# Position attention: the second row sum taken from the projection's bank and twice the input, softmax maxima and inverse sums held in PSUM

**Profiler page.** The page is one execution under the profiler, slowest core; times in us unless marked ns, Lnnn a source line. Parts: engine busy times, 40 slices in busy tenths (PEclk is TensorE's granted clock), DMA queues, the critical chain, the costliest instruction groups (busy, mean ns, idle before and its releaser), DMA issues. The chain is left out here.

```text
span 3397.9 us, 47645 instructions
## 1 busy us (share of the span) xinstructions
PE 2832.1 (83%) x16804; PEld 1853.0 (55%) x16836; DVE 2536.9 (75%) x5371; ACT 1354.9 (40%) x2077; POOL 1441.3 (42%) x1568
## 2 busy tenths in 40 slices
PE   5888888769999999999946777524899999999992
PEld 2445444424444444444324554422798999989992
DVE  4888888768888888888629999948666666666663
ACT  2445444226666666666733444210212122121223
POOL 0223332302433432343348788613445455455534
PEclk8999999869999999999967777655999999999996
DMA  2222232274554444545021222131333343333226
GB/s 84 99 100 99 100 112 99 84 153 81 96 102 77 91 99 72 102 96 88 23 72 50 83 68 75 51 90 34 70 70 57 59 73 69 60 57 71 48 32 212
DMA packets 205408, 276.63 MB, mean 81 GB/s; under 512 B 39441, under 2 KB 162834, under 8 KB 201746
## 3 DMA queue, kind: packets, MB, share of 16 engines
q1 hardware_dynamic: 174450, 230.96, 26.3%
q0 software_dynamic: 30720, 42.62, 8.3%
HBM read 164.11 MB, written 109.40 MB: 80 GB/s over the span
## 5 line engine op out<-in xcount | busy, mean ns | idle before, releaser
L990 ACT ACTIVATE b_pt<-b_s 128x1024 f32<-128x1024 f32 (+3 forms) x768 | 603.6, 810 | 347.3 <-PE b_s L938 272.5
L1016 DVE TENSOR_REDUCE b_cmax<-b_ring 128x1 f32<-128x512 f32 (+2 forms) x704 | 464.7, 686 | 74.2 <-PE b_ring L895 54.5
L2213 ACT ACTIVATE e_hid<-e_h 128x512 f32<-128x512 f32 x320 | 191.7, 599 | 755.2 <-PE e_h L2171 720.2
L895 PE MATMUL b_ring<-b_aug_k,b_aug_q 108*128 108x512 bf16 (+3 forms) x1536 | 454.7, 337 | 44.2 <-DMA b_aug_k<-d_split 24.3
L2130 POOL DMA_INDIRECT d_rows_all<-e_out,e_row x160 | 265.3, 1658 | 288.4 <-DVE e_out L2275 251.8
L938 PE MATMUL b_s<-b_aug_q,b_aug_k 111*128 111x512 bf16 (+3 forms) x1280 | 383.3, 318 | 1.1 <-ACT b_pt L990 0.9
L2185 PE MATMUL e_o<-e_w_high,e_hid_high 128*128 128x256 f32 x1280 | 362.6, 283 | 0.0
L2185 PE MATMUL e_o<-e_w_low,e_hid_high 128*128 128x256 f32 x1280 | 362.2, 283 | 0.0
L2185 PE MATMUL e_o<-e_w_high,e_hid_low 128*128 128x256 f32 x1280 | 359.3, 281 | 0.0
L1124 POOL TENSOR_SCALAR_AFFINE_SELECT b_pt<-b_pt 128x512 f32<-128x512 f32 x256 | 162.5, 635 | 437.2 <-ACT b_pt L990 437.2
L1013 DVE CUSTOM_DVE_ANT_0 b_ring<-b_ring,b_mask_f 128x384 f32<-128x384 f32 (+1 forms) x512 | 314.6, 636 | 31.4 <-PE b_ring L895 25.4
(11 more groups left out here) (243 smaller groups left out, 5709.9 us busy)
## 6 DMA issues: line engine op xcount, KB each, us to landing
d_split<-a_parts SPq DMA_DIRECT2D x64, 384.0 KB, 2.6
b_aug_q<-d_split SPq DMA_DIRECT2D x192, 128.0 KB, 4.2
b_aug_k<-d_split SPq DMA_DIRECT2D x192, 128.0 KB, 6.8
d_v<-a_vs SPq DMA_DIRECT2D x8, 2048.0 KB, 6.3
b_v<-d_v SPq DMA_DIRECT2D x16, 1024.0 KB, 10.6
e_w_full<-in_w SPq DMA_DIRECT2D x16, 1024.0 KB, 5.4
a_xt<-in_xT SPq DMA_DIRECT2D x8, 1024.0 KB, 7.2
a_xs<-in_x SPq DMA_DIRECT2D x8, 1024.0 KB, 5.4
```

What stands on the lines that cost most here:

```text
L895: mm = pe.matmul(own, q[0:SCORE_ROWS, hd, t * P:t * P + P], k[0:SCORE_ROWS, hd, 512 * kc:512 * kc + n_keys], start=n_keys > P, stop=not di ...
L990: act.activation(pt[:, k % 3, 2 * pair:2 * pair + 2, 0:n], s_bank[pair][:, :, 0:n], ACT.Exp).then_inc(exp_done.sem, 1)
L1016: dve.tensor_reduce(cmax[:, g, h0:h0 + heads, t, kc], by_head, AX.X, ALU.max).then_inc(ring_read.sem, 1)
L2213: act.activation(hid[:, n % HID, :], h_bank[n % H_BANKS][:, :], ACT.Gelu).then_inc(gelu_done.sem, 1)
```

**Timings so far.**

| what | value |
|---|---|
| median of three runs | 3391.18 us (3389.6 to 3391.18) |
| the profiled execution's own time | 3399.7 us |
| span of its trace | 3397.9 us |
| busy over the span: PE, DVE, ACT, POOL | 2832.1, 2536.9, 1354.9, 1441.3 us |
| busy in one turn (1925 to 1980 us): PE, DVE, ACT, POOL | 40.13, 52.70, 23.56, 44.73 us |

**Task.**

```python
# S = 8 (the batch axis), B = 1024 positions, H = 256
ln1 = _ln(hidden_states, ln1_weight, ln1_bias)
qkv = (ln1 @ qkv_weight.T).reshape(S, B, N_KV, (Q_PER_KV + 2) * HEAD_DIM)
scores = jnp.einsum('sbhd,tbhd->bhst', q, k) / jnp.sqrt(jnp.float32(HEAD_DIM))
attn = jax.nn.softmax(jnp.where(causal[None, None], scores, NEG), axis=-1)
attn_out = jnp.einsum('bhst,tbhd->sbhd', attn, v).reshape(S, B, H)
hidden_after_attn = hidden_states + attn_out @ proj_weight.T          # "ha"
...
return hidden_after_attn + moe.reshape(S, B, H)

# the caller: the layer norm's input is x + hidden_after_attn + moe
x = _layernorm(x + _L1_ffn_ref(x, ...), axis=-1)                      # x + ha is "rr"
```

**Modification.** The sum for the last layer norm is no longer made from `ha`, which the instruction before has just written to SBUF, and the input; it is made from the projection's PSUM bank and twice the input. The drain between the two sums falls away, and the bank is released behind the second sum instead of the first. The store of `rr` now waits for the release of the last bank. The tiles of the softmax maxima (`mx`) and inverse sums (`rs`) move from SBUF to the eighth PSUM bank; the instructions that write and read them stay as they were.

```diff
-        mx = sb("mx", [P, N * R, KV])
-        rs = sb("rs", [P, N * R, KV])
+        small_bank = bank("small")
+        mx = small_bank[:, 0:N * R * KV].rearrange("p (a g) -> p a g", g=KV)
+        rs = small_bank[:, 256:256 + N * R * KV].rearrange("p (a g) -> p a g", g=KV)
...
-        rr_done = sig("rr_done", 1)
...
             def store_sum(j):
-                sp.wait_ge(rr_done.sem, rr_done.at(j))
+                sp.wait_ge(p_read.sem, p_read.at(j, NP2 - 1))
...
                 dve.tensor_tensor(ha[:, hp, :], p_bank[p % 2][:, :].rearrange("p (t d) -> p t d", t=2),
-                                  x_back[:, hp, :], ALU.add).then_inc(p_read.sem, 1)
-                dve.drain()
-                ins = dve.tensor_tensor(rr[:, hp, :], ha[:, hp, :], x_back[:, hp, :], ALU.add)
-                if p == NP2 - 1:
-                    ins.then_inc(rr_done.sem, 1)
+                                  x_back[:, hp, :], ALU.add)
+                dve.scalar_tensor_tensor(rr[:, hp, :], x_back[:, hp, :], 2.0,
+                                         p_bank[p % 2][:, :].rearrange("p (t d) -> p t d", t=2), ALU.mult,
+                                         ALU.add).then_inc(p_read.sem, 1)
```

**Outcome.** The kernel now needs 0.55% less time.

| | before | after |
|---|---|---|
| median of five runs | 3390.29 us (3387.39 to 3391.18) | 3371.17 us (3367.56 to 3374.98) |
| ratio, with its 95% interval | | 0.9945 [0.9931, 0.996] |
| the profiled execution's span | 3397.9 us | 3368.4 us |
| position attention, from the front moments of the second 128 positions to the start of the last second moments | 459.16 us | 437.13 us |

The change makes the kernel 0.55% faster, 18.6 us by the ratio, between 13.6 and 23.4.

What follows compares the result with a forecast made beforehand. The prediction took VectorE to bound the stage, busy 52.70 of 55 us in a middle turn. Shedding 31 us, less 6 at GpSimd's unit 7 and 2 at the bank release, gave -23 us: 3368 us, between 3361 and 3377.

Steps and rivals of the forecast that it cites:

- That a PSUM operand ends the collision: VectorE's second row sum falls from 1384 to 680 ns, 22.5 us in all; small subtraction to about 0.4 us, 6.5 in all.
- The risk that the prediction named: Fused operation with a PSUM operand still collides: second sums stay 1.4 us, about 3396 us; chance of slower 0.03.
- That GpSimd gains too: In a middle turn, GpSimd's units 3 to 7 win back 1.4 us when the collisions with VectorE end.
- What VectorE sheds: In position attention: second sums 22.5 us, small subtractions 6.5, large ones about 2; some 31 us together.
- What does not reach the end: Of VectorE's 31 us, 6 are lost ahead of score sum 7 and about 2 to the later bank release.
- the later release of the projection's banks: Bank released 0.7 us later, TensorE's product for pair 2 close behind: about 2 us lost, mostly after the last turn.
- GpSimd's unit 7: Before score sum 7, a middle turn can gain only about 2.8 of 3.7 us shed; 6 us lost over six turns.
- the sum, 23 us: The kernel's whole forecast gain: -31 + 6 + 2 = -23 us, 0.7%.

**Why the prediction was right, and which term it had too small.**

The prediction was 3368 us, between 3361 and 3377; measured were 3371.17 us. The main cause of the gain is as forecast: in the kernel before, VectorE's second row sum (`rr`) and its subtraction of the softmax maximum read two SBUF tiles each while GpSimd multiplied in SBUF, and they took 1384 and 1227 ns on average; with one operand in PSUM they take 677 and 421 ns. With the second sum alone changed, the attention stage is 14.0 us shorter, with the maxima and inverse sums alone 8.8 us, with both 22.0 us (459.16 to 437.13). The whole kernel is 18.6 us faster by the ratio 0.9945 [0.9931, 0.996].

**That a PSUM operand ends the collision: right, and it is the operand.** The risk that the prediction named was that the fused operation collides with a PSUM operand too, as the plain sum did without one. It falls: all 32 of them took 673 to 679 ns. (The time given for that case, about 3396 us, is not what its terms add up to: eight waits of 1.5 us less the 8.5 us of the subtractions are 3.5 us, which gives about 3395.) When the second sum was written as the same fused operation but on two SBUF tiles, it took 1384 ns as before, and the kernel's ratio was 1.0 [0.999, 1.0009], so the operation is not the cause. That the second sum read a tile just written, behind a drain, is not the cause either, and the trace of before shows it. Here are two second sums of one turn with GpSimd's instructions beside them, first next to work on tiles of 128x8, then next to the large products:

```profile
1933.58 1.67 POOL L1653 TENSOR_TENSOR c_rstd<-c_var,c_neg_half 128x8 f32<-128x8 f32 x1
1933.86 0.69 DVE L1612 TENSOR_TENSOR c_rr<-c_ha,c_x_back 128x512 f32<-128x512 f32 x1
```

```profile
1938.39 1.56 POOL L1307 TENSOR_TENSOR c_prod<-c_qkv 128x640 f32<-128x640 f32 x1
1938.86 1.64 DVE L1612 TENSOR_TENSOR c_rr<-c_ha,c_x_back 128x512 f32<-128x512 f32 x1
```

```profile
1939.90 1.99 POOL L1307 TENSOR_TENSOR c_prod<-c_qkv 128x640 f32<-128x640 f32 x1
```

Of the 32 second sums, ten ran beside no large product of GpSimd, the first of each middle turn and the four behind the last turn, and took 0.69 us, with the same drain and the same two SBUF tiles. The other 22 began while such a product ran and took 1.19 to 2.39 us, and each ended 0.55 us after that product's end, whatever the moment it began. GpSimd pays in turn: its two products on 128x640 take 1.56 and 1.99 us here, and 1.56 and 1.55 us after the change. The Trainium skill, on the page "SBUF — State Buffer", section "Who interferes with whom", says that a VectorE instruction with two SBUF inputs contends with a GpSimd instruction that reads SBUF, and that one with at most one SBUF input, outside the two-port modes, does not. The traces agree for the large products, with 1384 against 677 ns; beside GpSimd's instruction on 128x8 tiles, 1.67 us long, no stretch shows.

**That GpSimd gains too: right.** Its score products of units 3 to 7 (a unit is one batch entry) went from 19.28 to 17.72 us in a middle turn, with no change in its code; 1.4 us were forecast, 1.56 measured.

**What VectorE sheds: forecast 31 us, measured 33.3 us of busy time, and 3.0 us of gaps in front of the second sums besides**, which the prediction left out; the small multiplication by the inverse sum also fell, in the first turn alone, from 1.65 to 0.42 us.

**What does not reach the end: forecast 8 us, measured about 14.** Here a term was mis-sized. The prediction gave the later release of the projection's banks 2 us, mostly after the last turn, and put the bulk, 6 us, on GpSimd's unit 7, the last score product, which score sum 7 of VectorE waits for. In the trace after, VectorE's wait for the projection grew by 11.8 - 1.6 = 10.2 us, of which 8.8 us came in the turns (1.29 us in a middle one) and 1.4 us after the last. Its waits for GpSimd grew by 2.7 us before value sums and 23.7 - 22.1 = 1.6 us before score sums, nearly all of the latter in the first turn; score sum 7 waited in no middle turn. The shedding was forecast too small by about 5 us and the waits by about 6, so the errors nearly cancelled, and that the sum, 23 us, came close to the stage's 22.0 is in part luck.

The missed step can be read from the kernel before. The row sums of a turn go in four pairs of rows through two PSUM banks, so TensorE can begin the product of pair 2 only when VectorE has released the bank of pair 0. Before the change VectorE released it at 1933.77 us and came for pair 2 at 1938.10, 4.33 us later, and the product was done by 1937.67, 3.90 us after the release. After the change VectorE comes for pair 2 within 2.65 us of the release (1867.35 to 1870.0). The release itself came later by one second sum, about 0.78 us, which the prediction counted. What it left out is that the same change also shortens the way to pair 2, by about 0.90 us: the second sum of pair 1 fell from 1.47 to 0.67 us, and the drain in front of it is gone. The 0.43 us of slack were spent, and 1.29 us of waiting came in their place. TensorE still starts when the bank is free, at the lower level of its clock. The windows of TensorE after, from the stretch before the product of pair 2 to the end of the product of pair 3 (start and end, length, busy, granted clock, DMA):

```profile
1863.23:1867.50 4.27, 0.00 (x1) 0.65 0.01 2
1867.50:1871.30 3.80, 3.80 (x9) 0.50 0.00 0
1871.30:1873.00 1.70, 1.70 (x9) 1.00 0.00 0
```

The engine had nothing to do for 4.27 us while it waited for the bank; then the product of pair 2 runs for 3.80 us at a granted clock of 0.50, the level of 1.2 GHz, and VectorE waits for it; the product of pair 3 runs at 1.00, the level of 2.4 GHz. In the kernel before the same stretch, 1933.80 to 1938.00 us, was also granted 0.50, but nobody waited for it.

**Whether that wait is the limit: half of it.** With the second sum alone changed, a third bank for the projection took away 1.44 us of waiting in a middle turn, and the turn shrank by 0.67 us, from 53.67 to 53.0; value sum 2 then waited 0.82 us for GpSimd's products. So the later release and GpSimd stand close behind each other, and the prediction's reading that GpSimd holds back part of the gain stands, but in that run at the value products and not at unit 7. With the maxima in PSUM as well a third bank was not run. There unit 7 is done only 0.04 to 0.86 us ahead of score sum 7 in the middle turns, against 1.29 us of waiting for the projection, so without that wait score sum 7 would likely meet unit 7, as the prediction had it; this is argued from the trace and not shown.

**What to carry to other kernels.**

When two engines work in SBUF at once, look for an instruction whose duration is longer than that of a neighbour of the same shape: if it reads two SBUF tiles and the neighbour only one, put one operand in PSUM, or take it from the bank where it still lies. The Trainium skill, on the page "VectorE: DVE Perf Modes", section "Rules for kernel authors", names a copy from PSUM to SBUF as an option when many operations follow; here the operation that read the first sum's result in SBUF, instead of the bank, was the slow one, 1384 against 677 ns, beside a busy GpSimd. Before counting such a gain, price the later release of the bank: take the time from the release to the next product's arrival as the trace has it, at the clock it has there, and compare it with the new, shorter way of the engine that comes for it. Here the product took 3.9 us from the release, and the way to it shrank from 4.33 to 2.65 us.

**What the runs showed of the hardware that was not expected.**

The collision is not a fixed price of an instruction. In the trace before, all 22 second sums that began while a large GpSimd product ran ended 0.55 us after its end, and all eight small subtractions 0.28 us after the product that ran when they began; so the price is what is left of the product at that moment, up to 1.7 us above the 0.69 us of an undisturbed second sum. That is why it can move: with the second sums shortened alone, the untouched small subtraction went from 1227 to 1671 ns, between 0.72 and 2.11 us by the moment it began, and with the maxima in PSUM to 421. What one instruction stops paying, the next one with two SBUF operands may pay, so that such instructions are best changed together.

One such instruction is left in this stage: VectorE's own product for the last batch entry, on 128x1024 numbers in two SBUF tiles. It took 2038 ns on average before and after, and all 16 of them ended 1.08 us after the end of the GpSimd product that ran when they began. What taking it out of GpSimd's way would bring, no run here shows.
